# Routing of three mixture-of-experts layers: scan instructions over expert-major counts, the choice on logits, weights and tile numbers beside the sending of rows

## The edit

The routing's arrays move from `big`, which the dense expert uses for its hidden values, to `key_on`, and the marks of the chosen expert are stored by expert and then by tile. In blocks 1 and 2 the choice is made on the logits with their maximum subtracted, and no longer on the softmax; ScalarE takes the exponential beside it. The five pairs of shifted adds over the tiles become one scan instruction with a vector that is zero at the first tile of each expert, and the matmul of the counts comes first, with a semaphore of its own. The second matrix is -1 below the diagonal and 0 elsewhere, so that the scan's inclusive sums plus its product give the ranks. The whole tiles per expert come from adding and taking away 2^23, their ends from a second scan. Weights, capacity and the tiles' expert numbers go into `weigh_and_count`, which runs on VectorE in the step of the sending, and the first numbering of the rows on GpSimd moves into the routing's step.

```diff
@@ -29,6 +29,7 @@
 RW = D + 1
 T_ALL = NB * P
 EMPTY = 24
+WHOLE = 2.0 ** 23
 EPS = 1e-5
 EPS_LN1 = 1e-6
 EPS_K = 1e-6
@@ -1205,16 +1206,15 @@
             quads(pe, step, logits if routed else None)
-def route(nc, sem, core, kind, gate, capacity):
-
-
-
-    chain, act_in, act_out, rank_in, rank_ready = sem("chain"), sem("act_in"), sem("act_out"), sem("rank_in"), sem("rank_ready")
+def route(nc, sem, core, kind):
+
+    chain, act_in, act_out, rank_in, count_ready, rank_ready = sem("chain"), sem("act_in"), sem("act_out"), sem("rank_in"), sem("count_ready"), sem("rank_ready")
     R = core.route
     N = NB * E
-    v3 = lambda a: a[:].rearrange("p (n e) -> p n e", e=E)
+    by_tile = lambda a: a[:].rearrange("p (n e) -> p n e", e=E)
+    by_expert = lambda a: a[:].rearrange("p (e n) -> p e n", n=NB)
+    tile_first = lambda a: a[:].rearrange("p (e n) -> p n e", n=NB)
     row = lambda a: a[:].rearrange("p (n o) -> p n o", o=1).to_broadcast([P, NB, E])
-    tg = core.gate[:, gate:gate + 1]
     two = kind == "top2"
     with nc.Block() as block:
         @block.vector
@@ -1227,77 +1227,46 @@
                 ins.then_inc(chain, 1)
                 dve.wait_ge(chain, done[0])
-            def first_of_largest(out, values, top, mark, best):
-
-                link(nc.vector.tensor_reduce(out=top[:], in_=v3(values), op=ALU.max, axis=AX))
-                link(nc.vector.tensor_tensor(v3(mark), v3(values), row(top), ALU.is_equal))
-                link(nc.vector.tensor_tensor(mark[:], mark[:], core.countdown[:], ALU.mult))
-                link(nc.vector.tensor_reduce(out=best[:], in_=v3(mark), op=ALU.max, axis=AX))
-                link(nc.vector.tensor_tensor(v3(out), v3(mark), row(best), ALU.is_equal))
+            def first_of_largest(out, values, exponent):
+
+                link(nc.vector.tensor_reduce(out=R.top[:], in_=by_tile(values), op=ALU.max, axis=AX))
+                last = nc.vector.tensor_tensor(by_tile(R.gap), by_tile(values), row(R.top), ALU.subtract)
+                if exponent:
+                    last.then_inc(act_in, 1)
+                    dve.wait_ge(act_in, 1)
+                else:
+                    link(last)
+                link(nc.vector.scalar_tensor_tensor(out=R.mark[:], in0=R.gap[:], scalar=0.0, in1=core.countdown[:], op0=ALU.is_equal, op1=ALU.mult))
+                link(nc.vector.tensor_reduce(out=R.best[:], in_=by_tile(R.mark), op=ALU.max, axis=AX))
+                link(nc.vector.tensor_tensor(tile_first(out), by_tile(R.mark), row(R.best), ALU.is_equal))
             if two:
                 dve.wait_ge(act_out, 1)
-                first_of_largest(R.one, R.prob, R.top, R.mark, R.best)
-
-                link(nc.vector.tensor_scalar(R.left[:], R.one[:], -1.0, 1.0, ALU.mult, ALU.add))
-                link(nc.vector.tensor_tensor(R.left[:], R.prob[:], R.left[:], ALU.mult))
-                link(nc.vector.tensor_tensor(R.left[:], R.left[:], R.one[:], ALU.subtract))
-                first_of_largest(R.other, R.left, R.top, R.mark, R.best)
-                link(nc.vector.tensor_tensor(R.chosen[:], R.one[:], R.other[:], ALU.add))
+                first_of_largest(R.one, R.prob, False)
+                link(nc.vector.scalar_tensor_tensor(out=by_tile(R.left), in0=tile_first(R.one), scalar=-2.0, in1=by_tile(R.prob), op0=ALU.mult, op1=ALU.add))
+                first_of_largest(R.other, R.left, False)
+                nc.vector.tensor_tensor(R.chosen[:], R.one[:], R.other[:], ALU.add).then_inc(rank_in, 1)
             else:
-                link(nc.vector.tensor_reduce(out=R.top[:], in_=v3(core.logits), op=ALU.max, axis=AX))
-                nc.vector.tensor_tensor(v3(R.left), v3(core.logits), row(R.top), ALU.subtract).then_inc(act_in, 1)
-                dve.wait_ge(act_out, 1)
-                link(nc.vector.tensor_reduce(out=R.best[:], in_=v3(R.prob), op=ALU.add, axis=AX))
-                link(nc.vector.reciprocal(R.top[:], R.best[:]))
-                link(nc.vector.tensor_tensor(v3(R.prob), v3(R.prob), row(R.top), ALU.mult))
-                first_of_largest(R.one, R.prob, R.top, R.mark, R.best)
-                link(nc.vector.tensor_copy(R.chosen[:], R.one[:]))
-            nc.vector.engine_nop().then_inc(rank_in, 1)
+                first_of_largest(R.one, core.logits, True)
+                nc.vector.engine_nop().then_inc(rank_in, 1)
+
+            dve.wait_ge(count_ready, 1)
+            link(nc.vector.tensor_tensor_scan(R.mark[:], core.running[:], core.bankT[1][:, 0:N], 0.0, ALU.mult, ALU.add))
+            link(nc.vector.tensor_scalar(R.tiles[:], by_expert(R.mark)[:, :, NB - 1], 0.5 * P - 0.5, 1.0 / P, ALU.add, ALU.mult))
+            link(nc.vector.tensor_scalar(R.tiles[:], R.tiles[:], WHOLE, None, ALU.add))
+            link(nc.vector.tensor_scalar(R.tiles[:], R.tiles[:], -WHOLE, None, ALU.add))
+            link(nc.vector.tensor_tensor_scan(R.ends[:], core.ones[:, 0:E], R.tiles[:], 0.0, ALU.mult, ALU.add))
+            nc.vector.tensor_tensor(R.starts[:], R.ends[:], R.tiles[:], ALU.subtract).then_inc(chain, 1)
+            done[0] += 1
             dve.wait_ge(rank_ready, 1)
-
-            link(nc.vector.memset(R.two[:], 0.0))
-            link(nc.vector.tensor_copy(R.two[:, E:N], core.bankT[1][:, 0:N - E]))
-            a, b = R.two, R.mark
-            for shift in (1, 2, 4, 8, 16):
-                k = shift * E
-                nc.vector.tensor_copy(b[:, 0:k], a[:, 0:k]).then_inc(chain, 1)
-                done[0] += 1
-                link(nc.vector.tensor_tensor(b[:, k:N], a[:, k:N], a[:, 0:N - k], ALU.add))
-                a, b = b, a
-
-            link(nc.vector.tensor_tensor(R.count[:], a[:, N - E:N], core.bankT[1][:, N - E:N], ALU.add))
-            link(nc.vector.tensor_tensor(v3(b).rearrange("p n e -> p e n"), R.count[:].rearrange("p (e o) -> p e o", o=1).to_broadcast([P, E, NB]),
-                                         core.tile_start[:].rearrange("p (n e) -> p e n", e=E), ALU.is_gt))
-            link(nc.vector.tensor_reduce(out=R.tiles[:], in_=v3(b).rearrange("p n e -> p e n"), op=ALU.add, axis=AX))
-            c, d = R.tiles, R.scan[0]
-            for k, other in ((1, R.scan[0]), (2, R.scan[1]), (4, R.scan[0])):
-                nc.vector.tensor_copy(other[:, 0:k], c[:, 0:k]).then_inc(chain, 1)
-                done[0] += 1
-                link(nc.vector.tensor_tensor(other[:, k:E], c[:, k:E], c[:, 0:E - k], ALU.add))
-                c = other
-            ends = c
-            link(nc.vector.tensor_tensor(R.starts[:], ends[:], R.tiles[:], ALU.subtract))
-            link(nc.vector.tensor_tensor(a[:], a[:], core.bankT[0][:, 0:N], ALU.add))
-            if capacity is not None:
-                link(nc.vector.tensor_scalar(R.left[:], a[:], float(capacity), None, ALU.is_le))
-                link(nc.vector.tensor_tensor(R.prob[:], R.prob[:], R.left[:], ALU.mult))
-
-            link(nc.vector.scalar_tensor_tensor(out=v3(a), in0=R.starts[:].rearrange("p (o e) -> p o e", o=1).to_broadcast([P, NB, E]), scalar=float(P),
-                                                in1=v3(a), op0=ALU.mult, op1=ALU.add))
+            link(nc.vector.tensor_tensor(R.rank[:], R.mark[:], core.bankT[0][:, 0:N], ALU.add))
+            link(nc.vector.scalar_tensor_tensor(out=by_expert(R.gap if two else R.left), in0=R.starts[:].rearrange("p (e o) -> p e o", o=1).to_broadcast([P, E, NB]), scalar=float(P),
+                                                in1=by_expert(R.rank), op0=ALU.mult, op1=ALU.add))
+            place = R.gap if two else R.left
             for c, one in enumerate((R.one, R.other) if two else (R.one,)):
-                link(nc.vector.tensor_tensor(b[:], one[:], a[:], ALU.mult))
-                link(nc.vector.tensor_reduce(out=R.best[:], in_=v3(b), op=ALU.add, axis=AX))
+                link(nc.vector.tensor_tensor(R.mark[:], one[:], place[:], ALU.mult))
+                link(nc.vector.tensor_reduce(out=R.best[:], in_=tile_first(R.mark), op=ALU.add, axis=AX))
                 link(nc.vector.tensor_scalar(core.slots[c][:], R.best[:], -1.0, None, ALU.add))
-                link(nc.vector.tensor_tensor(b[:], one[:], R.prob[:], ALU.mult))
-                link(nc.vector.tensor_reduce(out=R.best[:], in_=v3(b), op=ALU.add, axis=AX))
-                link(nc.vector.tensor_scalar(core.weights[c][:], R.best[:], tg, None, ALU.mult))
-
-            i3 = core.tile_number[:].rearrange("p (i e) -> p i e", e=E)
-            link(nc.vector.tensor_tensor(core.tile_mark[:].rearrange("p (i e) -> p i e", e=E), i3,
-                                         ends[:].rearrange("p (o e) -> p o e", o=1).to_broadcast([P, TILES2, E]), ALU.is_ge))
-            link(nc.vector.tensor_reduce(out=core.tile_sum[:], in_=core.tile_mark[:].rearrange("p (i e) -> p i e", e=E), op=ALU.add, axis=AX))
-            link(nc.vector.tensor_scalar(core.tile_expert[:], core.tile_sum[:], float(E - 1), None, ALU.min))
         @block.scalar
         def _(act):
@@ -1305,25 +1274,73 @@
```

(112 more changed lines are left out.)

## What the kernel has to compute

```python
scores = jax.nn.sigmoid(xf @ Wg.T + bg + bias)           # block 0
top_scores, top_idx = jax.lax.top_k(scores, 2)
...
probs = jax.nn.softmax(logits, axis=-1)                  # blocks 1 and 2
chosen_e = jnp.argmax(probs, axis=-1)
chosen_p = jnp.max(probs, axis=-1)
pos = jnp.take_along_axis(jnp.cumsum(onehot, axis=0), chosen_e[:, None], axis=1)[:, 0] - 1.0
kept = pos < C                                           # block 2 alone, C = 768
y = eo[chosen_e, pos_c] * (chosen_p * kept.astype(x.dtype))[:, None]
```

## Baseline

| what | value |
|---|---|
| time, median of 3 runs | 1793.76 us (1792.6 to 1795.57) |
| the profiled execution's own time | 1798.83 us |
| its span | 1796.8 us |
| its mean granted TensorE clock | 0.848 |
| busy: PE / DVE / ACT / POOL | 1321.7 / 1107.3 / 748.4 / 539.9 us |
| sends of rows (line 1328) | 128, busy 124.3 us in all |

### One profiled run, no edit

How to read it: one execution, slowest core, us unless ns; L and a number is a source line. 1 busy time by engine, 2 the same in 40 slices (tenths; PEclk the granted TensorE clock), 3 DMA queues, 4 the chain that set the end, 5 groups by cost and what they waited for, 6 DMA issues and landing times. The chain is left out here.

```text
span 1796.8 us, 40336 instructions
## 1 busy us (share of the span) xinstructions
PE 1321.7 (74%) x13176; PEld 1087.9 (61%) x13176; DVE 1107.3 (62%) x2682; ACT 748.4 (42%) x1884; POOL 539.9 (30%) x677
## 2 busy tenths in 40 slices
PE   4998974939993477504719999740973999999978
PEld 3886764628993366503617888630971777767756
DVE  6885765325555666432466888640548889899833
ACT  3553533415662365302405555310641444444443
POOL 4221200763442145145513333115441111111100
PEclk9998995969997698657858999955995999999979
DMA  6129300112223300002241000001213000000001
GB/s 197 33 44 166 50 2 1 49 46 67 64 65 85 108 25 1 1 29 71 66 146 37 14 13 10 3 8 52 66 56 100 7 7 6 6 7 6 3 12 35
DMA packets 100729, 79.14 MB, mean 44 GB/s; under 512 B 11376, under 2 KB 94448, under 8 KB 99696
## 3 DMA queue, kind: packets, MB, share of 16 engines
q1 hardware_dynamic: 91632, 58.92, 13.5%
q0 software_dynamic: 8960, 18.43, 3.2%
HBM read 46.77 MB, written 30.55 MB: 43 GB/s over the span
## 5 line engine op out<-in xcount | busy, mean ns | idle before, releaser
L589 ACT ACTIVATE big<-bankS 128x1024 f32<-128x1024 f32 x128 | 131.1, 1024 | 192.9 <-PE bankS L656 192.9
L1407 POOL DMA_INDIRECT outputs<-big,places x152 | 147.6, 971 | 181.1 <-DVE big L1440 176.2
L1457 ACT ACTIVATE key_on<-bankS,b 128x128 f32<-128x128 f32 x528 | 153.3, 369 | 104.1 <-PE bankS L1475 103.0
L1420 DVE COPY big<-w_big 128x512 f32 (+1 forms) x152 | 60.2, 396 | 214.0 <-PEq L1336 93.5
L505 DVE TENSOR_REDUCE xnT<-bankS 128x8 f32<-128x1024 f32 x128 | 156.4, 1222 | 30.7 <-PE bankS L649 30.6
L1475 PE MATMUL bankS<-key_on,big 128*128 128x128 f32 x1056 | 153.7, 287 | 15.7 <-issue 6.4
L649 PE MATMUL bankS<-kz,two 32*128 32x256 f32 x1024 | 151.4, 414 | 9.7 <-ACT two L618 5.1
L1469 PE MATMUL bankT<-ident,big 128*128 128x128 f32 x152 | 43.3, 289 | 153.2 <-DMA big<-rows_in 152.4
L1475 PEld LDWEIGHTS bankS<-key_on,big 128*128 128x128 f32 x1056 | 135.3, 198 | 27.7 <-issue 19.0
L656 PE MATMUL bankS<-two 32*128 32x256 f32 x1024 | 148.0, 406 | 3.9 <-issue 2.8
L408 PE MATMUL bankO<-v,big 128*128 128x96 f32 x1024 | 135.8, 282 | 9.1 <-ACT big L351 9.1
(11 more groups left out here) (296 smaller groups left out, 3211.7 us busy)
## 6 DMA issues: line engine op xcount, KB each, us to landing
big<-rows_in SPq DMA_DIRECT2D x38, 258.0 KB, 2.8
big<-outputs SPq DMA_DIRECT2D x16, 512.0 KB, 4.2
rows_in<-key_neg SPq DMA_DIRECT2D x5, 1548.0 KB, 18.4
ctxT<-in_ctxT SPq DMA_DIRECT2D x96, 64.0 KB, 1.8
w_big<-in_w SPq DMA_DIRECT2D x2, 2304.0 KB, 11.3
w_big<-in_w SPq DMA_DIRECT2D x2, 2048.0 KB, 10.4
outputs<-big,places POOLq DMA_INDIRECT x152
rows_in<-key_neg SPq DMA_DIRECT2D x2, 1032.0 KB, 24.3
```

What stands on the lines that cost most here:

```text
L589: nc.scalar.activation(B.probsT[n % 2][:, pair * 1024:(pair + 1) * 1024], ST[:], ACT.Exp).then_inc(expd, 1)
L1407: nc.gpsimd.indirect_dma_start(core.outputs, bass.IndirectOffsetOnAxis(ap=core.places[:, t:t + 1], axis=0), X.y[:, t % 8 * D:(t % 8 + 1) * ...
L1457: last = nc.scalar.activation(X.hT[t.in8 % 4][:, k * P:(k + 1) * P], S[t.slot][:, k * P:(k + 1) * P], w.act, bias=w.b1[:, bass.ds(e * C + ...
```

## On the chip

Faster: a run takes 1.7% less time than it did.

The changed kernel takes 1767.77 us, median of four runs (1765.3 to 1768.46); the kernel before, run beside it, 1794.66 (1792.6 to 1798.77). The ratio is 0.983, 95% interval 0.9812 to 0.9848: faster by 27 to 34 us, which is clear of noise and a little under 2%. The range of the prediction, 1755 to 1768, holds the time at its upper end.

The account below looks back on a forecast made before the run. The prediction took a serial chain, VectorE's routing followed by GpSimd's sends, to bound the kernel. Savings of 9.0, about 10.9 and 11.7 us in blocks 0, 1 and 2 plus 2.1 for numbering gave 33.7, hence 1760 us, range 1755 to 1768.

Parts of the forecast that it names:

- nothing hides the chain: Blocks 0 and 2: sends follow routing, the dense expert does not end block 0's step; time leaving routing comes off the end.
- The chain's own sum: VectorE's routing operations: block 2 to 7.8 us from 19.46, block 0 to about 12.6 from 21.65; block 1 saves about 10.9.
- The scan: Routing in each block: estimated at 0.7 us without a row; at twice that, three blocks would lose 2.1 us.
- The numbering: Between routing and first send: row numbering and its wait, 0.7 of 1.24 us, leaves three times, saving 2.1 us.
- the sum: All predicted savings over the three routed blocks and the numbering together: 33.7 us.
- The absolute time: Whole changed kernel: 1760 us predicted, range 1755 to 1768.
- The way to the other side: VectorE's work beside sends slows each from 1.27 to over 1.57 us apart, ending near 1798 us; chance of slower 0.02.

## Looking back

### Why the prediction was right in direction and nearly in size

**The cause.** The kernel is faster because VectorE's serial chain ahead of the first send of rows became shorter in the three routed blocks. From the last logits to the first send the traces show 25.23, 20.42 and 21.22 us before and 15.90, 9.30 and 9.29 us after: 32.38 us less. With idle VectorE operations of the same length put back there and all else of the change kept, the kernel took 1796.08 us beside 1796.28 of the kernel before (ratio 1.0003, interval 0.9986 to 1.0021). So the shorter chain is the whole of the measured gain, to within the 4 us that the interval leaves. The medians of four kernels with a part of the change taken back follow the same path: they are 23.4, 22.1, 24.6 and 34.0 us below the kernel before beside them, where the traces show their stretches 20.7, 23.8, 26.4 and 32.3 us shorter than before; the two agree to within 2.7 us.

**What of the change gave how much.** With the weights, the capacity and the tile numbers put back into the routing alone, the three stretches grew by 11.69 us; with shifted adds in place of the two scans by 8.57; with the choice made on the softmax again by 6.02; with the numbering of the rows put back behind the barrier by 0.13. If these parts add up, they are 26.4 of the 32.4. The remaining 6 us were not tried alone; the traces put there the counts' matmul that now comes first (VectorE waits 1.37 us instead of 2.31 in block 2), a clearing and a copy that fell away (0.27 and 0.29 us in block 2), fewer operations between the two choices of block 0, and the whole tiles by short arithmetic on eight numbers in place of two strided operations on 256 (0.62 and 0.61 us).

**That nothing hides the chain: right.** The prediction said that routing and sends follow one another, also in block 0, where a dense expert runs beside the sends. After the change TensorE still waits 31.95 us for the rows in block 0, where it waited 32.15, and the stretch from first send to first tile is 93.24 us where it was 93.28: the earlier sends brought the tiles forward by all of it.

**The chain's own sum: right, a little low.** From VectorE's first operation of the routing to the end of the slots the prediction had 12.6, about 7.8 and 7.8 us; the trace has 12.35, 7.59 and 7.58. The scan, which no trace had shown until then, was estimated at 0.7 us and took 0.69. The chain saved 32.3 us, where 31.6 were foretold. The Trainium skill, "DVE: opcode table, instruction layouts, handler registers and perf-mode slots", section "Datapath and trigger behaviour", says that the built-in scan feeds a result back to an earlier stage and "runs at half throughput". The trace agrees: the scan of 256 took 0.686 us and that of 8 took 0.174, 2.06 ns for each further element, and a plain product of 256 took 0.425 us, 1.04 ns for each element beyond the 0.166 us of a difference of 8.

**The numbering: the term that failed.** The prediction counted 0.7 us in each block, 2.1 in all, for the numbering of the rows and its wait, which left the place between the routing and the first send. It gave 0.04 us in each block: from VectorE's last operation to the first send it is 1.24 us with the numbering there and 1.20 without in blocks 1 and 2, 1.36 and 1.32 in block 0. With the numbering alone put back behind the barrier, the three stretches grew by 0.13 us in all. The profile's row that showed the send waiting 0.47 us for the numbering was read as a cost; in fact about the same time passes between the barrier and the first send in either case. What GpSimd does in it, no run here shows. With this term at 0.1 the sum would have been 31.7, and 32.4 was found.

**The absolute time: 7.8 us off, mostly not from the sum.** 1760 was foretold and 1767.77 measured. The path accounts for 1.3 us of that (33.7 against 32.4) and the higher median of before beside it, 1794.66 instead of 1793.76, for 0.9. The other 5.5 us are what the medians moved less than the traces, 26.9 against 32.4, and 4.7 of them lie in which executions were profiled: that of the kernel before took 4.2 us more than its median, that of the changed kernel 0.6 less. The interval of the gain, 27 to 34 us, holds the 32.4, and the 26.9 lies at its lower end. No part of the kernel outside the routing is seen to answer to the change: it took 1729.9 us in the profile before, 1731.0 in that after, and 1726.9 to 1734.2 in those of the five other kernels. The suspicion that an earlier routing makes the later stretches longer found no support: from the first expert tile of block 2 to the end it took 548.07 us with the change, but 546.44 with the routing padded to its old length and 543.13 with the shifted adds, whose routing is short. That 1767.77 lies within the range, 0.23 us from its upper end, is luck, as the four runs alone spread over 3.2 us.

**The way to the other side: it did not happen.** The prediction named as its strongest rival that VectorE's work beside the sends slows each of them. They still come 1.27 us apart in blocks 1 and 2; with that work taken out of the sending again, the stretch from first send to first tile was 0.33 us shorter in block 1 and 0.22 in block 2. Traces that all have the work there differ by as much (48.16, 47.77, 47.85, 47.86 and 47.93 us in block 1), so no cost of it is shown.

### What to carry to other kernels

Where a chain of short dependent operations stands alone between two stages, count its links to the one result that the next stage waits for; everything else in it can go beside that stage, and here that was the largest part, 11.69 of 32.4 us. A scan that replaces five rounds of shifted adds pays even at two times the cost of an element: 0.72 us here against 2.98. And a wait that the profile puts down to a producer is not yet time to be won: the row named the numbering as what came last, 0.7 us were expected from taking it away, and 0.04 came.

### What was not expected of the hardware

- GpSimd's first indirect DMA behind a barrier starts 1.20 us after the last operation that it needs in blocks 1 and 2, and 1.24 us after it with a numbering of 0.25 us and its semaphore in between.
- VectorE operations on 256 elements with one operand strided by 128 bytes took 0.58 to 0.60 us where a contiguous one took 0.42; the expert-major layout, which the scan needs, pays these 0.17 us twice in blocks 1 and 2 and five times in block 0, against the 2.85 us that the scans save in each.
- The stretch ahead of the first routing, with 3,714 matmuls in each trace, took from 281.94 to 293.59 us in seven executions, which ran on more than one chip. The mean granted clock does not order them: 281.94 us came with 0.93, 285.09 with 0.91 and 293.59 with 0.94. Between 140 and 200 us TensorE did 751 and 774 matmuls in the two longest (288.43 and 293.59 us) and 856 to 887 in the other five; what sets the two apart there, no run here shows. The kernel with 293.59 us, with the numbering put back, takes 1767.48 us in the median, as the changed one. Differences of a few us between medians of four runs say little here, and the stretches of the traces say much.
